# Q times the kept K-V products, head by head in 32-row matmuls, behind P1 of the up group

### What is the reference?

```python
xn = _layernorm(x)
q = elu(heads(xn @ Wqk + bqk));  k = elu(heads(xn @ Wqk + bqk))
v = silu(xn @ Wv + bv);          u = silu(xn @ Wu + bu)
kv  = einsum('bhnd,bhne->bhde', k, heads(v))      # 32 x 32 for each head
out = einsum('bhnd,bhde->bhne', q, kv)            # the product that is changed
out = u * layernorm(out, ln_g, ln_b)              # over all 512 features of a token
s = out @ Wo + bo
g = silu((silu(xn @ w_gate.T) * (xn @ w_up.T)) @ w_down.T)
x + s * g
```

### What was edited?

attend multiplies each head alone: weights are 32 rows (the features of a head) by 128 tokens of Q, the moving operand is the head's 32 x 32 block of kvblk. The head's place j among the four of a 128-row group chooses the rows of the array and the bank (4 + j), and the tokens' block b and the group m choose the columns in the bank. All of attend is reported by one increment of o_ready. It is issued behind P1 of the up group. VectorE reads a token block across four banks; the small operations behind bn_stats stand behind u2 and u3 of the up group.

```diff
-        bank = [ctx.enter_context(nc.psum_tensor(f"bank{b}", [P, TILE], F32)) for b in range(8)]
+        banks = ctx.enter_context(nc.psum_tensor("bank", [P, 8, TILE], F32))
+        bank = [banks[:, b, :] for b in range(8)]
...
             def attend(s, C):
                 pe.wait_ge(kv_added, 1 + NT)
                 pe.wait_ge(q_loaded, 16 * (s + 1))
+                pe.wait_ge(f_added, 8 * C + 8)
                 for b in range(NB):
-                    pe.wait_ge(f_added, 8 * C + NK + b + 1)
                     for m in range(NK):
-                        last = pe.matmul(bank[4 + b][:, m * P:(m + 1) * P], half_of(ra, 0)[:, m, b * P:(b + 1) * P],
-                                         kvblk[:, m, :], start=True, stop=True)
-                    last.then_inc(o_ready, 1)
+                        for j in range(P // DH):
+                            own = slice(j * DH, (j + 1) * DH)
+                            last = pe.matmul(bank[4 + j][:, b * P + m * DH:b * P + (m + 1) * DH],
+                                             half_of(ra, 0)[own, m, b * P:(b + 1) * P], kvblk[own, m, own],
+                                             start=True, stop=True)
+                last.then_inc(o_ready, 1)
...
-            def run_group(gamma):
+            def run_group(gamma, meanwhile=None):
...
                 one_product(gamma, 0, BA, A11, 0, True)
+                if meanwhile:
+                    meanwhile()
...
-                    if p == 1 and c % 2 == 1:
-                        attend(c // 2, C - 1)
                     if p == 1 and c % 2 == 0:
                         transpose_z(c // 2 - 1, C - 1)
-                    run_group(up(p, c))
+                    if p == 1 and c % 2 == 1:
+                        run_group(up(p, c), lambda: attend(c // 2, C - 1))
+                    else:
+                        run_group(up(p, c))
...
             def o_block(b):
-                return bank[4 + b][:, :]
+                return banks[:, 4:8, b * P:(b + 1) * P]
...
-            def z_apply(n, source, dst):
+            def z_apply(n, dst):
                 dve.wait_ge(ln_rstd, n + 1)
                 for b in range(NB):
-                    dve.tensor_scalar(dst[:, b, :], source(b), mean[:, b:b + 1], rstd[:, b:b + 1],
-                                      ALU.subtract, ALU.mult).then_inc(z_normal, 1)
+                    dve.tensor_scalar(dst[:, b, :].rearrange("p (m j e) -> p j m e", m=NK, j=P // DH),
+                                      o_block(b).rearrange("p j (m e) -> p j m e", m=NK), mean[:, b:b + 1],
+                                      rstd[:, b:b + 1], ALU.subtract, ALU.mult).then_inc(z_normal, 1)
...
                     if p == 1 and c % 2 == 1:
-                        ln_stats_of(NT + c // 2, o_block, lambda b: dve.wait_ge(o_ready, NB * (c // 2) + b + 1))
+                        ln_stats_of(NT + c // 2, o_block, lambda b: dve.wait_ge(o_ready, c // 2 + 1))
...
                     u_sums(up(p, c))
+                    if p == 1 and c % 2 == 1:
+                        ln_terms_of(NT + c // 2)
```

More of the change, by code:

```diff
@@ L373, in _ @@
                         s = c // 2
-                        sp.wait_ge(o_ready, NB * s)
+                        sp.wait_ge(o_ready, s)
                         sp.dma_start(half_of(ra, 0), q_dram[s]).then_inc(q_loaded, 16)
@@ L382, in _ @@
             sp.dma_start(raw[:, :, :], w_o).then_inc(wo_loaded, 16)
-            sp.wait_ge(o_ready, NB * NT)
+            sp.wait_ge(o_ready, NT)
             sp.dma_start(y_fp32(0), y_dram[0]).then_inc(y_loaded[0], 16)
@@ L814, in ln_stats_of, with ln_terms_of @@
                     dve.bn_stats(stats[:, b, :], source(b)).then_inc(ln_stats, 1)
+            def ln_terms_of(n):
                 mean_e, dev_e, mean_o, dev_o = (stats[:, :, i] for i in (1, 2, 4, 5))
@@ L839, in x_stats @@
                 ln_stats_of(i, lambda b: nat(i)[:, b, :], lambda b: dve.wait_ge(x_loaded[i % 2][b], 16 * (i // 2 + 1)))
+                ln_terms_of(i)
             def x_shift(i):
@@ L1133, in _ @@
                                 dve.wait_ge(q_stored[j], 32)
-                        z_apply(NT + s, o_block, half_of(rb, 0))
+                        z_apply(NT + s, half_of(rb, 0))
             for n in range(8):
```

### What does the profiler show before the change?

How to read it: one execution, slowest core, us unless ns; L and a number is a source line. 1 busy time by engine, 2 the same in 40 slices (tenths; PEclk the granted TensorE clock), 3 DMA queues, 4 the chain that set the end, 5 groups by cost and what they waited for, 6 DMA issues and landing times.

```text
span 717.3 us, 10183 instructions
## 1 busy us (share of the span) xinstructions
PE 698.0 (97%) x3722; PEld 580.7 (81%) x3722; DVE 450.6 (63%) x692; ACT 319.0 (44%) x560; POOL 401.8 (56%) x397
## 2 busy tenths in 40 slices
PE   6999999999999999999999999999999999999997
PEld 5887888888888888877888888788878887888786
DVE  6587346646665584678655365756676576758864
ACT  4759654333263445435387642334243423523340
POOL 4559797375654665546558776545654546333341
PEclk8999999999999999999999999999999999999999
DMA  6203531412211010202036442107102510433682
GB/s 198 81 30 117 193 124 39 176 31 69 79 30 58 30 60 31 88 1 102 30 147 236 128 167 71 43 6 263 59 31 69 196 58 30 146 118 105 253 297 109
DMA packets 21904, 73.54 MB, mean 103 GB/s; under 512 B 2784, under 2 KB 2784, under 8 KB 18912
## 3 DMA queue, kind: packets, MB, share of 16 engines
q1 hardware_dynamic: 21856, 72.89, 28.8%
HBM read 55.06 MB, written 17.83 MB: 102 GB/s over the span
## 4 chain that ended last, share of the span: by engine, by line
PE 86%; DVE 8%; POOL 2%; issue 2%; ACT 1%; DMA 1%; SPq 0%; DVEq 0%; POOLq 0%; ACTq 0%
PE bank L1159 27%; PE bank L1161 26%; PE bank L1160 26%; PE bank L1301 2%; POOL wop_lo L455 1%; DVE rb L833 1%; PE bank L1251 1%; PE bank L1177 1%; DMA f<-in_x 1%; PE bank L1310 1%; PE bank L1263 1%; DVE xb_lo L1066 1%; DVE f L883 1%; DVE hb L992 1%; DVE xb_lo L851 1%
## 5 line engine op out<-in xcount | busy, mean ns | idle before, releaser
L444 POOL TENSOR_TENSOR wop_lo<-raw,wop_hi 128x512 fp32r<-128x512 f32 x80 | 83.0, 1038 | 140.7 <-ACT wop_hi L541 136.2
L1159 PE MATMUL bank<-xt_hi,wop_hi 128*128 128x512 f32 x352 | 137.5, 390 | 5.4 <-DVE u L918 5.4
L1160 PE MATMUL bank<-xt_lo,wop_hi 128*128 128x512 f32 x352 | 137.0, 389 | 0.0
L1161 PE MATMUL bank<-xt_hi,wop_lo 128*128 128x512 f32 x352 | 137.0, 389 | 0.0
L1051 DVE TENSOR_TENSOR f<-f,bank 128x512 f32<-128x512 f32 x112 | 76.9, 687 | 72.2 <-PE bank L1161 72.1
L1159 PE MATMUL bank<-xb_hi,wop_hi 128*128 128x512 f32 x272 | 107.5, 395 | 1.9 <-DVE hb L935 1.4
L1161 PE MATMUL bank<-xb_hi,wop_lo 128*128 128x512 f32 x272 | 105.9, 389 | 0.0
L1160 PE MATMUL bank<-xb_lo,wop_hi 128*128 128x512 f32 x272 | 105.9, 389 | 0.0
L444 POOL TENSOR_TENSOR wop_lo<-wsum,wop_hi 128x512 fp32r<-128x512 f32 x80 | 101.7, 1293 | 0.0
L1161 PE MATMUL bank<-h_hi,wd_lo 128*128 128x512 f32 x256 | 99.6, 389 | 0.0
L1159 PE MATMUL bank<-h_hi,wd_hi 128*128 128x512 f32 x256 | 99.6, 389 | 0.0
(11 more groups left out here) (118 smaller groups left out, 1155.6 us busy)
## 6 DMA issues: line engine op xcount, KB each, us to landing
raw<-in_w_in SPq DMA_DIRECT2D x40, 512.0 KB, 3.7
raw_down<-in_w_down SPq DMA_DIRECT2D x16, 512.0 KB, 3.5
q_dram<-rb SPq DMA_DIRECT2D x4, 1024.0 KB, 4.9
ra<-q_dram SPq DMA_DIRECT2D x4, 1024.0 KB, 7.3
ra<-u_dram SPq DMA_DIRECT2D x4, 1024.0 KB, 5.2
y_dram<-ra SPq DMA_DIRECT2D x3, 1024.0 KB, 9.3
f<-in_x SPq DMA_DIRECT2D x8, 256.0 KB, 6.5
raw<-in_w_v SPq DMA_DIRECT2D x4, 512.0 KB, 6.1
```

Of the source, the lines that this page charges most:

```text
L444: pool.tensor_tensor(wop(wop_lo, gamma, op, ops), src, f32(wop(wop_hi, gamma, op, ops)), ALU.subtract)\
L1159: pe.matmul(out, w[0], a[0], start=first, stop=False, skip_group_check=onto)
L1160: pe.matmul(out, w[0], a[1], start=False, stop=False, skip_group_check=onto)
L1161: return pe.matmul(out, w[1], a[0], start=False, stop=last, skip_group_check=onto)
```

### What were the times without the change?

| | |
|---|---|
| time, median of 3 (lowest to highest) | 717.27 us (716.84 to 718.28) |
| the profiled execution: own time, span | 719.32 us, 717.3 us |
| TensorE matmul busy | 698.0 us (97%) |
| VectorE busy | 450.6 us (63%) |
| GpSimd, ScalarE busy | 401.8 us (56%), 319.0 us (44%) |
| chain that ended last | TensorE 86%, VectorE 8% |
| mean granted TensorE clock | 0.994 |

### Faster or slower?

The kernel now needs 1.8% more time.

The changed kernel takes 731.01 us (median of 4, 727.84 to 733.82) where the kernel before, timed again, takes 717.77 us (716.84 to 719.02): a ratio of 1.018, interval 1.0155 to 1.0204. It is slower by 13.2 us. The profiled execution took 729.44 us, span 727.4 us, at a mean granted clock of 0.984 (before: 717.3 us at 0.994). The four executions had clocks of 0.984, 0.979, 0.990 and 0.979, and the one with the highest clock was the fastest.

The account below looks back on a forecast made before the run. TensorE was taken as the bound, with VectorE briefly behind three of four attend calls. Savings of 1.0 us at three calls and 1.1 us at the fourth, about 4 us, gave 713.0 us, range 706.5 to 721.0.

Parts of the forecast that it names:

- I take 2.4 us: At each call of attend: estimated time with 128 short matmuls, between bounds of 1.2 and 3.5 us, saving 1.1 us a call.
- upper bound of 3.5 us: At a call of attend: each short matmul costs as much as a full one, 0.11 us, but four run at once.
- u3 and C22 come in time: In the up group: bn_stats starts after the whole call, but VectorE's idle time (1.25 us ahead of u2) absorbs it.
- the tail moves up by 1.0 us: Behind attend: C21 starts about 452.6 instead of 453.63, and z_apply to u3 follows; 1.0 us saved at each of three calls.
- strongest way to the other side: At attend: 32-row loads of 128 columns do not overlap, a call takes 7 us, total 731 us; slower by over 0.2%: 0.21.

### Why was the prediction wrong?

The forecast was 713.0 us with a range of 706.5 to 721.0, faster by about 4 us. The kernel took 731.01 us, 13.2 us slower than before.

**The main cause: the stretch of short matmuls brings TensorE's clock down.** The forecast did not look at the clock. A call of attend (Q times the kept K-V products) is a stretch of 128 recorded 32-row matmuls. In the changed kernel's profiled execution the granted clock fell from 1.00 to 0.50 (2.4 to 1.2 GHz) at three of the four calls: 3.3 us into the first, 2.9 us into the fourth, and 0.2 us behind the end of the second. It stayed there for 3.4, 6.8 and 3.4 us, while full matmuls started 0.43 instead of 0.23 us apart; by estimate that loses 6.4 us. With full 128-row matmuls at the same place the clock held at 1.00 at all four calls and the kernel took 723.64 us: the form costs 7.4 us of the 13.2. The transfers beside the first call were as heavy (133 GB/s), so they are not the cause. With the same short matmuls cut into four parts of 1.0 us between full ones the clock also held at all four calls, so it is not their number either. In one profiled execution of each kernel, it fell at 8 of 12 calls where the short matmuls with 128 weight columns ran in one stretch (the changed kernel, the one with half the moving columns, the one with the small operations first), and at none of 12 where they were cut in parts or the matmuls were full (three kernels).

**The first term of the sum that failed: "I take 2.4 us" for a call, 1.1 us saved.** A call took 3.70 us where the clock held, against 3.49 before, so nothing was saved. The estimate leaned on accumulate_kv, the kernel's K-V product, where 128 recorded matmuls with weights of 32 columns took 1.2 us, and it allowed only a part of the difference for weights of 128 columns. With half the moving columns a call stayed at 3.69 us; with 32 weight columns, and so a quarter of the output, it took 1.22 us. So 32-row matmuls do overlap, but each with 128 weight columns takes 29 ns; four are 116 ns, about what a full one costs (3.49 us / 32 = 109 ns). The forecast's upper bound of 3.5 us came nearest, and it was passed. The recorded loads have a median of 187 ns for 32 rows by 128 columns, 192 ns for 128 by 128, and 104 ns for 32 by 32. The Trainium skill, "TensorE: Matmul & The Clock Gate", section "LDWEIGHTS (loading the stationary operand)", says that a load's time goes by its columns and that 32 rows load no faster than 128. These records agree on the rows, and on the columns in direction. Narrower weights give fewer output partitions too, which no run separates from the load.

**"u3 and C22 come in time", and the tail moves up by 1.0 us: half of it failed.** u3 is a sum and C22, C21 are output blocks that VectorE forms from a group's products; z_apply writes the normalized rows behind them, ahead of the next gate group's u3. TensorE did not wait for u3 or C22 in the up group. But C21 itself waits for TensorE. Counted from the end of the down projection (441.68 before, 440.37 after) it came after 13.88 us where it had come after 11.95: 1.9 us later, behind a call of 4.03 us and slow matmuls, and not 1.0 us earlier. And the tail from C21 to z_apply grew from 5.20 to 5.84 us, so that TensorE's wait for u3 in the next gate group rose from 1.4 to between 2.1 and 2.2 us at three places.

The forecast put the later place of the statistics' small operations, behind u2 and u3, at nothing. It explains most of the longer wait: with full matmuls, putting them back ahead of u2 cut the waits from 2.38 to 1.7 us, and with them went the drops of the clock at two of those waits; it gave back 3.9 us (3.4 us with the short matmuls). They feed GpSimd's rstd, and its weight sums follow: late, they run beside VectorE's h products, which feed the down projection. At the first call such a product runs from 455.56 to 456.78, and the sum beside it ends at 456.24. The Trainium skill, "SBUF — State Buffer", section "SBUF: two separate sides", says that of a VectorE operation with two SBUF inputs and a GpSimd operation that reads SBUF, the one that starts second is blocked until the first has ended. The 1.22 instead of 0.69 us agrees, though no run took the sums away to prove it.

**What is left.** Full matmuls at the new place, behind the up group's first product P1, with the small operations first and one report for the whole call took 719.79 us, 2.2 us above before (1.0014 to 1.0049 of it): the place and the single report did not pay either. The trace shows 0.3 us more wait at each of three places; where the rest went is open.

**The forecast's strongest way to the other side gave 731 us, and that this time came was luck.** It had calls of 7 us whose loads do not overlap. They took 3.7 to 4.4 us; the clock, the longer waits and the late statistics made up the rest.

### What carries over to other kernels?

Count a short matmul by the columns of its weights as well as by those that move: leaving out zeros in the rows and in the moving operand gained nothing here while 128 weight columns were still loaded for each. Before a stretch of full matmuls is replaced by narrow ones, or a wait of TensorE is lengthened by half a microsecond, look at the granted clock around it: the slow matmuls that follow can cost more than the stretch or the wait itself. And where small operations feed another engine, moving them behind larger ones moves that engine's other work too.

### What did the runs show of the hardware that was not expected?

- TensorE was recorded busy without a gap through the call and the clock fell all the same: in the changed kernel's first call after 3.3 us of 32-row matmuls (441.82 to about 445.1), in the fourth after 2.9 us, while in the third 3.70 us of them passed without a drop.
- A pause of TensorE can do the same, not each time. At waits for u3 of 1.4 to 1.7 us no drop followed in the three kernels that had them (nine waits). At waits of 2.1 to 2.4 us the clock fell, in the wait or within 1.2 us of its end, at one of three in the changed kernel, two of three with full matmuls in its place, two of three with 32 weight columns and one of three with half the moving columns; at 2.79 us, with the short matmuls in four parts, at two of three.
- Times go with the mean clock: the seven executions above 726 us of the changed kernel and of the same kernel with the small operations first had clocks of 0.979 to 0.990, the ten with full matmuls at the new place 0.993 to 0.998 at 718.3 to 724.4 us.
